# Expert stages: a list of tokens by slot, row fetches and result scatters inside the slot loop

**Profiler page.** How to read it: one execution, slowest core, us unless ns; L and a number is a source line. 1 busy time by engine, 2 the same in 40 slices (tenths; PEclk the granted TensorE clock), 3 DMA queues, 4 the chain that set the end, 5 groups by cost and what they waited for, 6 DMA issues and landing times. The chain is left out here.

```text
span 2548.7 us, 28388 instructions
## 1 busy us (share of the span) xinstructions
PE 1872.0 (73%) x8237; PEld 659.4 (26%) x8238; DVE 1911.7 (75%) x2976; ACT 1227.2 (48%) x1732; POOL 1079.0 (42%) x997
## 2 busy tenths in 40 slices
PE   3390578888888888888874329149998898898995
PEld 3390222222222222222211329012222221221222
DVE  5024399999989999999898702249898799899982
ACT  1120355656555555555551002005775676676673
POOL 1525366666766666666662052632301401310101
PEclk9995777777777777777766569558998899999997
DMA  4123333333222333322230212120020020020000
GB/s 144 49 63 48 69 67 67 67 67 67 55 51 61 67 67 67 66 58 57 53 66 0 67 49 65 42 68 21 18 73 16 18 79 23 16 81 19 21 20 11
DMA packets 130396, 132.77 MB, mean 52 GB/s; under 512 B 35502, under 2 KB 79842, under 8 KB 130274
## 3 DMA queue, kind: packets, MB, share of 16 engines
q1 hardware_dynamic: 114658, 117.67, 19.7%
q0 software_dynamic: 4096, 8.40, 1.1%
q10 hardware_dynamic: 11520, 5.25, 0.7%
HBM read 67.68 MB, written 27.26 MB: 37 GB/s over the span
## 5 line engine op out<-in xcount | busy, mean ns | idle before, releaser
L709 POOL TENSOR_TENSOR mamba_dBu<-mamba_u_rep,mamba_Bs 128x1024 f32<-128x1024 f32 x256 | 598.9, 2353 | 297.9 <-DVE mamba_hs L1068 220.2
L1703 DVE TENSOR_REDUCE tail_top<-tail_ps_m 128x1 f32<-128x512 f32 x1024 | 638.4, 683 | 103.9 <-PE tail_ps_m L1602 97.2
L1488 ACT ACTIVATE tail_pT<-tail_ps_s 128x1024 f32<-128x1024 f32 x512 | 505.1, 1022 | 284.6 <-PE tail_ps_s L1613 283.0
L816 ACT ACTIVATE mamba_psA<-mamba_dt_rep,mamba_aneg 128x512 f32<-128x512 f32 x512 | 349.4, 688 | 455.0 <-DVE mamba_hs L1068 454.8
L1602 PE MATMUL tail_ps_m<-tail_ks,tail_qs 48*128 48x512 bf16 x1024 | 352.5, 410 | 98.6 <-DVE tail_top L1703 52.2
L943 PE MATMUL mamba_psY<-mamba_hC,mamba_sel_y 128*64 128x512 f32 x1024 | 363.4, 799 | 70.4 <-DVE mamba_hC L1077 70.4
L1068 DVE TENSOR_TENSOR_SCAN mamba_hs<-mamba_psA,mamba_dBu 128x512 f32<-128x512 f32 x256 | 298.8, 1209 | 50.9 <-POOL mamba_dBu L709 31.9
L1068 DVE TENSOR_TENSOR_SCAN mamba_hs<-mamba_psA,mamba_state,mamba_dBu 128x512 f32<-128x512 f32 x256 | 314.2, 1269 | 29.9 <-POOL mamba_dBu L709 18.9
L1077 DVE TENSOR_TENSOR mamba_hC<-mamba_hs,mamba_psC 128x1024 f32<-128x1024 f32 x256 | 306.5, 1198 | 7.2 <-issue 5.0
L1613 PE MATMUL tail_ps_s<-tail_qs,tail_ks 51*128 51x512 bf16 x1024 | 306.9, 395 | 1.2 <-ACT tail_pT L1488 1.1
L1629 PE MATMUL tail_ps_o<-tail_pT,tail_v_aug 128*9 128x512 f32 x2048 | 280.8, 622 | 0.7 <-ACT tail_pT L1488 0.7
(11 more groups left out here) (283 smaller groups left out, 2112.0 us busy)
## 6 DMA issues: line engine op xcount, KB each, us to landing
mamba_Bs<-b_rows SPq DMA_DIRECT2D x32, 1024.0 KB, 10.1
mamba_dt_rep<-mamba_part SPq DMA_DIRECT2D x64, 256.0 KB, 4.5
mamba_u_rep<-mamba_part SPq DMA_DIRECT2D x64, 256.0 KB, 4.8
moe_w<-in_L_ffn_W_dram SPq DMA_DIRECT2D x16, 512.0 KB, 7.9
q_rows<-tail_part SPq DMA_DIRECT2D x24, 256.0 KB, 3.3
k_rows<-tail_part SPq DMA_DIRECT2D x24, 256.0 KB, 3.7
tail_qs<-q_rows SPq DMA_DIRECT2D x64, 96.0 KB, 2.5
tail_ks<-k_rows SPq DMA_DIRECT2D x64, 96.0 KB, 2.5
```

The lines of the kernel that those rows point to most:

```text
L709: pool.tensor_tensor(dBu[:, g % B_RING], u_rep[:, k, 2 * h:2 * h + 2, :], Bs[:, k, p:p + 1, :].broadcast_to([P, 2, W]), ALU.mult).then_inc ...
L816: act.activation(psA[:, n % A_RING], dt_rep[:, u % 2, q], ACT.Exp, scale=aneg[:, layer(u), p, q:q + 1]).then_inc(s["dA"], 1)
L1488: act.activation(pT[:, t % 2, j, :], ps_s[:, j, :], ACT.Exp, scale=SCALE).then_inc(s["prob"], 1)
L1703: v.tensor_reduce(top[:, g % 2, j, q, c:c + 1], bank(("max", k, m)), AX.X, ALU.max).then_inc(s["read_v"], 1)
```

**Timings so far.**

| | before |
|---|---|
| time, median of 3 runs | 2541.01 us (2537.59 to 2547.51) |
| the profiled execution's own time | 2550.77 us |
| span of the profiled execution | 2548.7 us |
| TensorE matmul busy | 1872.0 us (73%) |
| VectorE busy | 1911.7 us (75%) |
| ScalarE busy | 1227.2 us (48%) |
| GpSimd busy | 1079.0 us (42%) |
| the first expert stage, first scatter (58.91 us) to start of its last gather (229.08 us) | 170 us |
| the second expert stage, 1416.68 us (first statistics) to 1637.15 us (last update) | 220 us |

**Computes.**

```python
def _L0_ffn_ref(hidden_states, Wr, br, W1, W2):
    x = hidden_states.reshape(-1, h)
    route = jax.nn.sigmoid(x @ Wr + br)
    max_prob = jnp.max(route, axis=1, keepdims=True)
    max_ind = jnp.argmax(route, axis=1)
    out = jnp.zeros_like(x)
    for e in range(n_experts):
        mask = (max_ind == e)[:, None].astype(x.dtype)
        y = jax.nn.gelu(x @ W1[e], approximate=False) @ W2[e]
        out = out + mask * y
    out = out * max_prob
    return out.reshape(b, s, h)
...
    x = x + 0.5 * _L0_ffn_ref(_layernorm(x, axis=-1), L0_ffn_Wr, L0_ffn_br, L0_ffn_W1, L0_ffn_W2)
    x = x + _L0_attn_ref(_layernorm(x, axis=-1), ...)
    x = x + 0.5 * _L0_ffn_ref(_layernorm(x, axis=-1), L0_ffn_Wr, L0_ffn_br, L0_ffn_W1, L0_ffn_W2)
```

**Patch.** A slot's 128 rows are no longer put in order in advance. The normalized rows go to DRAM unsorted, in four plain transfers. From each token's place come a slot number (place / 128) and a row (place mod 128); one-hot arrays of both are multiplied on TensorE, in 32 accumulated bf16 matmuls, into a list that holds for each slot and row the token that belongs there (empty rows get a spare address behind the results). In the loop GpSimd fetches each slot's rows by the list with one indirect DMA, four slots ahead at most, and scatters the slot's results by the list with another one. Four plain transfers bring the results back in token order. The copy of a slot's `W1` goes from GpSimd to VectorE, the statistics are taken in two halves, TensorE transposes the normalized rows directly without a copy by ScalarE, routing and experts are one block instead of two, and the loop is unrolled. Lines that only move are left out below.

```diff
-def moe_stage(nc, stage, x_tok, ident, tri, ones_bf, Wr, br, W1, W2, sorted_x, sorted_y, clear_sorted):
+def moe_stage(nc, stage, x_tok, ident, tri, ones_bf, Wr, br, W1, W2, x_rows, y_rows):
...
     F = W1.shape[2]
     FB = F // P
     SLOTS = TILES + E
...
-    y_slots = sorted_y.rearrange("(n p) c -> p n c", p=P)
+    PARTS = 4
+    PT = TILES // PARTS
+    RX = RY = 4
...
-        xn_ring = mem.sb("xn_ring", [P, 2, 4, C])
...
+        row_no = mem.sb("row_no", [P, P])
+        col_no = mem.sb("col_no", [P, SLOTS])
+        tok_no = mem.sb("tok_no", [P, TILES])
+        spare = mem.sb("spare", [P, SLOTS])
+        hot_row = mem.sb("hot_row", [P, TILES, P], BF16)
+        hot_col = mem.sb("hot_col", [P, TILES, SLOTS])
+        paid = mem.sb("paid", [P, TILES, 2, SLOTS], BF16)
+        id_f = mem.sb("id_f", [P, 2, SLOTS])
+        ids = mem.sb("ids", [P, 2, SLOTS], U32)
+        xs = mem.sb("xs", [P, RX, C])
         xsT = mem.sb("xsT", [P, 2, P])
         w1s = mem.sb("w1s", [P, 2, F])
         hT = mem.sb("hT", [P, 2, FB, P])
...
+            for q in range(PARTS):
+                sp.wait_ge(s_norm, PT * (q + 1))
+                sp.dma_start(x_rows.rearrange("(t p) c -> p t c", p=P)[:, PT * q:PT * (q + 1), :],
+                             xn[:, PT * q:PT * (q + 1), :]).then_inc(s_kept, 16)
+            sp.wait_ge(s_kept, 16 * PARTS)
+            for k in range(RY):
+                sp.wait_ge(s_out[k], 16 * (SLOTS // RY))
+            for q in range(PARTS):
+                sp.dma_start(yg[:, PT * q:PT * (q + 1), :],
+                             y_rows[0:TOKENS].rearrange("(t p) c -> p t c", p=P)[:, PT * q:PT * (q + 1), :]
+                             ).then_inc(s_back[q], 16)
+
...
+            pool.wait_ge(s_col, 1)
+            pool.tensor_tensor(paid[:, :, 1, :], hot_col[:],
+                               split[:, 0, 1, :].rearrange("p (t a) -> p t a", a=1).broadcast_to([P, TILES, SLOTS]),
+                               ALU.mult).then_inc(s_paid, 1)
+
+            def gather(j):
+                if j >= RX:
+                    pool.wait_ge(s_xsT, j - RX + 1)
+                pool.indirect_dma_start(xs[:, j % RX, :], None, x_rows,
+                                        bass.IndirectOffsetOnAxis(ids[:, 1, j:j + 1], 0)).then_inc(s_xs[j % RX], 16)
+
+            def scatter(j):
+                pool.wait_ge(s_ys, j + 1)
+                pool.indirect_dma_start(y_rows, bass.IndirectOffsetOnAxis(ids[:, 0, j:j + 1], 0), ys[:, j % RY, :],
+                                        None).then_inc(s_out[j % RY], 16)
+
+            pool.wait_ge(s_ids, 1)
+            pool.wait_ge(s_kept, 16 * PARTS)
+            for j in range(RX):
+                gather(j)
+            for j in range(SLOTS):
+                if j + RX < SLOTS:
+                    gather(j + RX)
+                scatter(j)
+
...
+            pe.wait_ge(s_paid, 2)
+            for t in range(TILES):
+                if t % PT == 0:
+                    pe.wait_ge(s_row, t // PT + 1)
+                last = pe.matmul(inv_ps, hot_row[:, t, :], paid[:, t].rearrange("p a j -> p (a j)"), start=(t == 0),
+                                 stop=(t == TILES - 1))
+            last.then_inc(s_inv, 1)
+
+            def turn_x(j):
+                pe.wait_ge(s_xs[j % RX], 16 * (j // RX + 1))
+                pe.transpose(xsT_ps[:, 0:P], xs[:, j % RX, :], ident[:]).then_inc(s_xsT, 1)
...
+            def down(j):
+                e = pe.value_load(slot_i[0:1, j:j + 1], min_val=0, max_val=E - 1)
+                if j >= 2:
+                    pe.wait_ge(s_ys, j - 1)
+                pe.wait_ge(s_gelu, j + 1)
+                for q in range(FB):
+                    last = pe.matmul(y_ps[:, j % 2, 0:C], hT[:, j % 2, q, :], w2[:, bass.ds(e, 1), q, :],
+                                     start=(q == 0), stop=(q == FB - 1))
+                last.then_inc(s_down, 1)
...
+            for j in range(SLOTS):
+                if j + 1 < SLOTS:
+                    up(j + 1)
+                if j + 2 < SLOTS:
+                    turn_x(j + 2)
+                down(j)
...
+            stats(0, TILES // 2)
+            norm_factors(v, own, nb, TILES // 2)
+            for g in range(GROUPS):
+                if g == GROUPS // 2:
+                    norm_factors(v, own, nb, TILES // 2, TILES // 2)
+                for t in range(4 * g, 4 * g + 4):
+                    v.tensor_scalar(xn[:, t, :], x_tok[:, t, :], nb["mean"][:, t:t + 1],
+                                    nb["rstd"][:, t:t + 1], ALU.subtract, ALU.mult).then_inc(s_norm, 1)
+                if g >= 1:
+                    copy_xT(g - 1)
+                if g < GROUPS // 2:
+                    stats(TILES // 2 + 4 * g, 4)
+            copy_xT(GROUPS - 1)
+
...
+            own.step(v.tensor_tensor(place[:, 1], tok_no[:], pos, ALU.subtract))
+            own.step(v.tensor_copy(place_i[:], place[:]))
+            own.count(v.tensor_scalar(split_i[:, 0], place_i[:], P - 1, None, ALU.bitwise_and))
+            own.step(v.tensor_scalar(split_i[:, 1], place_i[:], 7, None, ALU.arith_shift_right))
+            own.step(v.tensor_copy(split[:], split_i[:]))
+            cols = col_no[:].rearrange("p (a j) -> p a j", a=1).broadcast_to([P, TILES, SLOTS])
+            v.tensor_tensor(hot_col[:], cols, over(split[:, 1, 0, :], SLOTS), ALU.is_equal).then_inc(s_col, 1)
+            v.wait_ge(s_col, 1)
+            v.tensor_tensor(paid[:, :, 0, :], hot_col[:], over(split[:, 1, 1, :], SLOTS), ALU.mult).then_inc(s_paid, 1)
+            rows = row_no[:].rearrange("p (a r) -> p a r", a=1).broadcast_to([P, PT, P])
+            for q in range(PARTS):
+                v.tensor_tensor(hot_row[:, PT * q:PT * (q + 1), :], rows,
+                                over(split[:, 0, 0, PT * q:PT * (q + 1)], P), ALU.is_equal).then_inc(s_row, 1)
+            own.step(v.tensor_tensor(slot_no[:], slot_no[:],
+                                     end.rearrange("p (a e) -> p a e", a=1).broadcast_to([P, SLOTS, E]), ALU.is_ge))
+            own.step(v.tensor_reduce(slot_e[:], slot_no[:], AX.X, ALU.add))
+            own.step(v.tensor_scalar(slot_e[:], slot_e[:], float(E - 1), None, ALU.min))
+            own.step(v.tensor_copy(slot_i[:], slot_e[:]))
+            v.wait_ge(s_inv, 1)
+            own.step(v.scalar_tensor_tensor(out=id_f[:, 0], in0=inv_ps[:, 0:SLOTS], scalar=float(P), in1=spare[:],
+                                            op0=ALU.mult, op1=ALU.add))
+            own.step(v.tensor_tensor(id_f[:, 0], id_f[:, 0], inv_ps[:, SLOTS:2 * SLOTS], ALU.add))
+            own.step(v.tensor_scalar(id_f[:, 1], id_f[:, 0], float(TOKENS - 1), None, ALU.min))
+            v.tensor_copy(ids[:], id_f[:]).then_inc(s_ids, 1)
...
+            def stage_w1(j):
+                e = v.value_load(slot_i[0:1, j:j + 1], min_val=0, max_val=E - 1)
+                if j >= 2:
+                    v.wait_ge(s_up, j - 1)
+                v.tensor_copy(w1s[:, j % 2, :], w1[:, bass.ds(e, 1), :]).then_inc(s_w1, 1)
...
+            v.wait_ge(s_w, 16 * E)
+            for j in range(2):
+                stage_w1(j)
+                copy_x(j)
+            for j in range(SLOTS):
+                if j + 2 < SLOTS:
+                    stage_w1(j + 2)
+                    copy_x(j + 2)
+                copy_y(j)
+            for t in range(TILES):
+                if t % PT == 0:
+                    v.wait_ge(s_back[t // PT], 16)
+                v.scalar_tensor_tensor(out=x_tok[:, t, :], in0=yg[:, t, :], scalar=best[:, t:t + 1],
+                                       in1=x_tok[:, t, :], op0=ALU.mult, op1=ALU.add)
...
-                for t in range(TILES):
-                    pool.indirect_dma_start(sorted_x, bass.IndirectOffsetOnAxis(pos_i[:, t:t + 1], 0), xn[:, t, :],
-                                            None).then_inc(s_scat, 16)
-                pool.wait_ge(s_scat, 16 * TILES)
...
-                for k in range(2):
-                    pool.wait_ge(s_out[k], 16 * (SLOTS // 2))
-                for t in range(TILES):
-                    pool.indirect_dma_start(yg[:, t, :], None, sorted_y,
-                                            bass.IndirectOffsetOnAxis(pos_i[:, t:t + 1], 0)).then_inc(s_gath[t // (TILES // 4)], 16)
```

More of the change, by code:

```diff
@@ L145, in _ @@
             pool.wait_ge(made, 2)
-def moe_stage(nc, stage, x_tok, ident, tri, ones_bf, Wr, br, W1, W2, sorted_x, sorted_y, clear_sorted):
+def moe_stage(nc, stage, x_tok, ident, tri, ones_bf, Wr, br, W1, W2, x_rows, y_rows):
     TILES = x_tok.shape[1]
+    TOKENS = TILES * P
     E = Wr.shape[1]
@@ L159, in moe_stage @@
     GROUPS = TILES // 4
-    x_slots = sorted_x.rearrange("(n p) c -> p n c", p=P)
-    y_slots = sorted_y.rearrange("(n p) c -> p n c", p=P)
+    PARTS = 4
+    PT = TILES // PARTS
+    RX = RY = 4
     with ExitStack() as stack:
@@ L175, in moe_stage @@
         best = mem.sb("best", [P, TILES])
-        pos = mem.sb("pos", [P, TILES])
-        pos_i = mem.sb("pos_i", [P, TILES], U32)
```

(220 more changed lines are left out.)

115 lines of the change are left out of this document (removed).

**Estimate beforehand.** GpSimd's indirect issues were to bound the loop: 12 - 3 + 11 + 94 + 16 = 130 us per expert stage, 44 us less, with 6 to 10 us taken back by the clock; likeliest 2465 us, between 2440 and 2508.

**Effect.** The edit saved 2.9% of the run time.

| | before | after |
|---|---|---|
| time, median of 4 runs each on the same chip | 2540.22 us (2537.59 to 2547.51) | 2470.61 us (2455.52 to 2477.55) |
| span of the profiled execution | 2548.7 us | 2464.8 us |
| first expert stage, first statistics to last update | 11.90 to 233.91: 222.0 us | 11.10 to 193.92: 182.8 us |
| second expert stage, the same | 1416.68 to 1637.15: 220.5 us | 1373.23 to 1554.05: 180.8 us |

The ratio is 0.9714 (95% interval 0.9662 to 0.9765), 60 to 86 us less. In the two profiled executions the expert stages are 39.2 and 39.7 us shorter; Mamba between them, which is the same program, came out 3.5 us shorter as well.

What follows compares the result with a forecast made beforehand.

Steps and rivals of the forecast that it cites:

- What paces the loop: In the expert slot loop, GpSimd sets the pace with 80 issues where it did 64; a slot costs 2.5 us instead of 1.9.
- statistics in halves, up to the places: Before the places are known in each expert stage, splitting the statistics gives back some 3 us.
- the list, places to first fetch: In front of the slot loop, building the list costs 11 us on VectorE, 12 us with matmuls and slot numbers.
- first slot, first fetch to first scatter: At the loop's start, the first slot fills its chain in about 11 us, estimated from matmuls at the half clock.
- loop, first scatter to end of the last: After the first slot, GpSimd makes 75 indirect issues at 1.26 us each, 94 us per stage.
- draining, reading back, updates: At each expert stage's end, draining, reading results back in order and the last updates cost about 16 us, an estimate.
- The step that failed: In the loop, TensorE about 75% busy would not hold its clock; a slot nears 2.8 us, losing 6 to 10 us per stage.
- The strongest way to slower: Gaps hold TensorE at half clock through the loop: 4.6 us per slot, 183 us per loop, kernel near 2620 us; slower 0.06.

**Why the prediction was right, and which step of it was not.**

**The main cause.** Before, an expert stage spent about 45 us scattering rows before its first slot, and another 44 us gathering and adding results after its last store had landed (1593.37 to 1637.15 us in the second stage), with TensorE idle. The windows of both stretches in the second stage (time of the stretch, then the busy time of TensorE's matmuls, its weight loads, VectorE, ScalarE and GpSimd, the granted clock, the DMA share and GB/s):

```profile
1463.00:1507.60 44.60, 0.00 (x0) 0.00 (x0) 1.18 (x4) 0.00 (x0) 30.78 (x32) 0.50 0.14 47
...
1593.00:1640.00 47.00, 0.00 (x0) 0.00 (x0) 10.62 (x43) 1.28 (x1) 32.53 (x35) 0.52 0.17 47
```

The change puts the indirect transfers inside the slot loop. With all fetches put back before the first slot and all scatters after the last, and everything else of the change kept, the second stage took 74.5 us more and the kernel 2617.00 us (one run), against 2470.61 us with the change and 2541.62 to 2555.89 us before it. So the overlap carries the gain; the rest of the change alone would lose time, about 35 us per stage, which the list and 16 more issues account for.

**What paces the loop: right.** The prediction said that GpSimd would set the pace with two issues per slot, and that a slot would therefore cost 2.5 us instead of 1.9. It takes about 2.57 us. With the scatter replaced by a plain store from ScalarE, which leaves out putting the results back in token order, the pace went back to 1.90 us and the kernel to 2419.14 us; with a third issue per slot the stage grew by 49.5 us, 1.24 us for each added issue; with half of the second matmul left out, the stretch from the list to the last update in the second stage stayed at 124.0 us after 124.2. What fills GpSimd is not the whole transfer: most issues occupied it for 0.94 to 1.00 us, while the rows landed 2.3 us (scatters) to 2.6 us (fetches) from issue in the median. The Trainium skill states of GpSimd's transfers that the profiled end is where the last descriptors are finished, not where the data have been moved (Perfetto Trace Analysis, "DMA Instruction — SWDGE (GPSIMD)"). The trace agrees with it by these two pairs of numbers.

**The sum, term by term, in the second stage.**

| term | predicted | measured |
|---|---|---|
| statistics in halves, up to the places | 3 us less | 2.2 us less (45.8 to 43.6) |
| the list, places to first fetch | 12 us | 13.3 us (1416.82 to 1430.16) |
| first slot, first fetch to first scatter | 11 us | 10.2 us (to 1440.38) |
| loop, first scatter to end of the last | 94 us | 99.7 us (to 1540.09) |
| draining, reading back, updates | 16 us | 14.0 us (to 1554.05) |

Together 135.0 us where 130 was said, and so 39.7 us less per stage instead of 44. The loop is off by most, 5.7 us. Each issue takes 0.97 to 1.00 us plus 0.30 between two, 1.28 us and not 1.26, which is some 1.8 us for 75. Most of the rest came at the end: when no more fetches were left, a slot cost GpSimd a single issue and TensorE longer than that, and GpSimd waited 1.15, 1.81 and 0.82 us for results instead of 0.30. The prediction gave no working for its 11 us of the first slot and its 16 us at the end; they came out at 10.2 and 14.0 us.

**The step that failed.** The prediction took 6 to 10 us per stage off again because TensorE, busy for 75% of the loop, would not hold its clock, as in Mamba. TensorE was busy for 82% and 79% of the two loops (83.19 of 101.50 us, 82.03 of 103.40) and had 0.98 and 0.99 of the upper level, 2.4 GHz. That is almost nothing lost: in the first stage the clock dipped once, and GpSimd then waited 1.28 and 0.85 us for results instead of 0.30. These 1.5 us are an upper bound, since the fetch had also come late: after another late fetch, with the clock at 1.00, GpSimd waited 1.07 us. For Mamba the prediction read 80 to 90% busy and a clock of 0.7 off the slices; over the stage it is 78% and 0.75. The comparison also set unlike things side by side, because a busy share measured at a low clock contains longer matmuls: the same four matmuls of Mamba took 1.98 us at 713.01 us and 1.08 us at 719.83 us of the kernel before. And the 6 to 10 us do not follow from the prediction's own terms: 1.9 us at a clock of 0.7 is 2.7 us, and 2.8 us instead of 2.52 would be 11 us for 40 slots. The time still fell close to the likeliest value (2470.61 against 2465 us) because this loss did not come while the loop term was 5.7 us too small: two errors of opposite sign, and in that part luck.

**The strongest way to slower.** The prediction's way to a slower kernel, near 2620 us, needed the half clock through the whole loop. (Its terms, 183 us for the loop in place of 94, add up to some 2630 us.) It did not occur even with a third issue per slot, where the clock averaged 0.91.

**What stays open.** Single runs of the kernel after lie 22 us apart, more than any term above is off. The two expert stages account for 78.9 us in the profiled executions, while the medians differ by 69.6 us; the other 9 us lie within that spread. Mamba, the same program in all, took 1179.3 to 1193.3 us in the six profiled executions, and longest in that of the plain store, which was the slowest of its four runs. So Mamba is a likely source of much of the spread, but no run shows why it varies.

**What to carry to other kernels.**

When an indirect pass stands alone before or after a loop, count its issues at their measured pace and lay them inside the loop; the loop here then cost the larger of the two paces, not their sum, and some 3 us at its end, although the number of issues grew from 64 to 80 per stage. The next bound can be read at once from the issuing engine's idle time: 0.30 us between all issues meant that every issue taken from GpSimd would shorten the loop until TensorE's 1.90 us per slot. That pace was reached when ScalarE stored the results plainly, in slot order, instead of GpSimd's scatter. The Trainium skill advises that spreading transfers over the engines that can issue them may help when the making of descriptors is the bottleneck (Perfetto Trace Analysis, "DMA Optimizations"). That run agrees, with 26.1 and 27.9 us less in the two stages, though its store was also of a simpler kind; a way to give part of the indirect issues to another engine and keep the token order was not tried.

**What the runs showed of the hardware that was not expected.**

The same busy share went with quite different clocks. In the windows of the kernel before, its expert loop and its Mamba stage:

```profile
1516.00:1584.00 68.00, 68.00 (x603) 67.98 (x602) 20.58 (x71) 20.90 (x35) 21.47 (x35) 1.00 0.23 67
...
240.00:1400.00 1160.00, 908.60 (x2140) 259.69 (x2140) 1032.19 (x1149) 608.81 (x1012) 713.22 (x400) 0.75 0.28 59
```

Mamba has TensorE busy for 78% of the time and a mean clock of 0.75 between its two levels, 1.2 and 2.4 GHz; the new loops have 79 to 82% and 0.98 to 0.99. With three issues per slot TensorE was busy for 69% (99.60 of 144.50 us), less than in Mamba, and had 0.91. So the share of a long stretch does not tell the clock, the less so as the clock itself changes the share: in Mamba the same four matmuls took 1.98 us where the clock was low and 1.08 us where it was 1.00.

```profile
713.01 1.98 PE L943 MATMUL mamba_psY<-mamba_hC,mamba_sel_y 128*64 128x512 f32 x4
...
719.83 1.08 PE L943 MATMUL mamba_psY<-mamba_hC,mamba_sel_y 128*64 128x512 f32 x4
```

In the expert loops the falls followed a wait of TensorE for a fetch, but the length of that wait does not tell either. In the first stage of the kernel after, the clock fell after a wait of 1.29 us (at 89.32 us; the 5 us from 88.00 us had a mean of 0.77) and stayed at 1.00 after one of 1.17 us (at 121.75 us). In the second stage with three issues per slot it fell after waits of 0.99, 1.03, 1.06, 1.12, 1.14 and 1.88 us, and stayed up after waits of 1.07, 1.22, 1.28, 1.34 and 1.58 us, among others. The longest wait after which it stayed up, and the multiplication by `W1` that followed, still at 1.06 us:

```profile
1611.38 0.33 PE L320 MATMUL moe_xsT_ps<-ident,moe_xs 128*128 128x128 f32 x1 [1.58 <-DMA moe_xs<-x_rows,moe_ids]
...
1613.22 1.06 PE L326 MATMUL moe_big_ps<-moe_xsT,moe_w1s 128*128 128x128 f32 x8
```

What decides it, no run here shows.

GpSimd leaves 0.30 us between two indirect issues even when nothing is waited for: in all of these runs, most issues of 0.94 to 1.00 us cost 1.25 to 1.29 us each in a row.
